# First mixture of a two-block network by pairs of images: 256-slot pieces, two-part gelu, gathers per pair, earlier crossing steps

**Trace summary.** One profiled execution on the slowest core, in us unless ns is written; L12 is line 12 of the kernel. 1 busy time (PEld: TensorE's weight loads), 2 busy tenths in 40 slices (PEclk: granted clock), 3 DMA queues, 4 the chain that ended last, 5 costly groups with the idle time before them and its releaser, 6 DMA issues.

```text
span 423.2 us, 7924 instructions
## 1 busy us (share of the span) xinstructions
PE 333.3 (79%) x3149; PEld 248.6 (59%) x3149; DVE 280.7 (66%) x491; ACT 236.6 (56%) x395; POOL 83.7 (20%) x76
## 2 busy tenths in 40 slices
PE   5999888128769879888889637699995798999923
PEld 2979645112346556556565432488584567999923
DVE  2245885883897688998865586477667965765610
ACT  4399866546756758894566623866545154342400
POOL 0000000000120000067600005760000000678342
PEclk9896898757999989999999957999996699999985
DMA  8992000000001001137320001111000000332421
GB/s 308 411 408 105 0 2 0 0 6 2 2 0 51 27 25 51 40 118 191 103 76 0 26 25 50 51 51 28 26 26 14 25 26 26 88 103 70 123 87 50
DMA packets 25562, 29.83 MB, mean 70 GB/s; under 512 B 2352, under 2 KB 21040, under 8 KB 25520
## 3 DMA queue, kind: packets, MB, share of 16 engines
q1 hardware_dynamic: 22416, 24.01, 17.0%
q0 software_dynamic: 2048, 4.20, 3.8%
q10 hardware_dynamic: 1056, 1.05, 0.8%
HBM read 19.82 MB, written 9.44 MB: 69 GB/s over the span
## 4 chain that ended last, share of the span: by engine, by line
PE 37%; DVE 17%; ACT 9%; issue 5%; DMA 1%; POOL 1%; POOLq 0%; DVEq 0%; ACTq 0%
PE psum L561 8%; PE psum L551 8%; PE psum L573 5%; PE psum L581 4%; PE psum L533 4%; PE psum L634 3%; PE psum L704 2%; ACT H L876 2%; DVE HTF L1253 2%; DVE HTF L1247 2%; DVE HTF L1262 2%; DVE WF L1056 2%; ACT HTF L891 2%; DVE XGF L1157 1%; ACT HTF L882 1%
## 5 line engine op out<-in xcount | busy, mean ns | idle before, releaser
L561 PE MATMUL psum<-WF,HTF 128*128 128x128 f16 x1152 | 84.3, 226 | 19.8 <-DVE HTF L1253 16.5
L561 PEld LDWEIGHTS psum<-WF,HTF 128*128 128x128 f16 x1152 | 74.7, 102 | 41.8 <-DVE HTF L1253 24.2
L551 PE MATMUL psum<-XGF,WF 128*128 128x512 f16 (+1 forms) x384 | 80.3, 335 | 7.5 <-DVE HTF L1262 4.7
L1455 POOL DMA_INDIRECT XC<-y_rows,row x32 | 32.8, 1025 | 208.3 <-DMA y_rows<-YS 199.9
L1262 DVE SCALAR_TENSOR_TENSOR HTF<-psum,HTF 128x512 f16<-128x512 f32 x64 | 43.9, 689 | 37.2 <-ACT HTF L891 37.0
L876 ACT ACTIVATE H<-psum,sm,pre_scale 128x512 f32<-128x512 f32 x64 | 49.3, 774 | 33.3 <-PE psum L551 33.2
L891 ACT ACTIVATE HTF<-psum 128x512 f16<-128x512 f32 x64 | 37.9, 595 | 50.7 <-PE psum L573 28.3
L1253 DVE SCALAR_TENSOR_TENSOR HTF<-H,hid_scale,HTF 128x1024 f16<-128x1024 f32 x32 | 42.5, 1330 | 10.0 <-ACT HTF L882 7.3
L551 PEld LDWEIGHTS psum<-XGF,WF 128*128 128x128 f16 x384 | 34.1, 100 | 20.9 <-DVE HTF L1262 6.2
L846 ACT ACTIVATE XGF<-psum 128x1024 f16<-128x1024 f32 x25 | 25.5, 1021 | 26.6 <-PE psum L533 26.3
L1056 DVE SCALAR_TENSOR_TENSOR WF<-WF,WS 128x512 f16<-128x512 f32 x48 | 35.5, 780 | 4.7 <-ACT WF L792 4.7
(11 more groups left out here) (182 smaller groups left out, 471.6 us busy)
## 6 DMA issues: line engine op xcount, KB each, us to landing
WF<-in_l1w SPq DMA_DIRECT2D x16, 512.0 KB, 15.7
WF<-in_l0w SPq DMA_DIRECT2D x8, 512.0 KB, 11.7
y_rows<-YS SPq DMA_DIRECT2D x16, 256.0 KB, 2.3
y_rows<-YS SPq DMA_DIRECT2D x32, 128.0 KB
X<-in_x ACTq DMA_DIRECT2D x2, 512.0 KB, 5.5
out<-X SPq DMA_DIRECT2D x4, 256.0 KB, 2.2
sm<-in_small SPq DMA_DIRECT2D x1, 638.5 KB, 6.5
cst<-in_const SPq DMA_DIRECT2D x1, 576.0 KB, 8.3
```

Of the source, the lines that this page charges most:

```text
L551: last = mm(psum[:, bank * BANK + k * L.SPU:bank * BANK + (k + 1) * L.SPU], weight(L, e, wp, (st * L.CPS + k) * P), XG[:, xp, u * L.SPU:(u ...
L561: last = mm(psum[:, bank * BANK + t * P:bank * BANK + (t + 1) * P], HT[:, v, hp, ch * L.SPU + t * P:ch * L.SPU + (t + 1) * P], weight(L, e ...
L1455: nc.gpsimd.indirect_dma_start(out=buf[:, j, :], out_offset=None, in_=src, in_offset=bass.IndirectOffsetOnAxis(ap=at[:, j:j + 1], axis=0), ...
```

**Timings so far.**

| what | value |
|---|---|
| median of 3 runs | 427.09 us (425.52 to 427.14) |
| profiled execution, its own time | 425.04 us |
| its span in the trace | 423.2 us |
| TensorE matmul busy | 333.3 us (79%) |
| VectorE busy | 280.7 us (66%) |
| ScalarE busy | 236.6 us (56%) |
| GpSimd busy | 83.7 us (20%) |

**Reference program.**

```python
x = x + _L0_conv_ref(_ln_c(x), ...)          # attention-like mixer
t = _to_tokens(x)
t = t + _L0_ffn_ref(_ln_t(t), ...)           # first mixture, 8 experts:
    # top 2 of x @ gate_w.T, softmax of the two;
    # for e in range(8):
    #     h = gelu(x @ w1[e].T + b1[e]);  y = h @ w2[e].T + b2[e]
    #     out += weight_of_e * y
x = _from_tokens(t, x)
x = x + _L1_conv_ref(_ln_c(x), ...)          # squeeze, 1x1 and 3x3 convolutions
t = _to_tokens(x)
t = t + _L1_ffn_ref(_ln_t(t), ...)           # second mixture, 16 experts, capacity 64 per image
```

**Change tried.** A unit of the first mixture becomes two experts with the 256 slots of one pair of images, so each chunk covers two pieces of 128 hidden values for 256 slots of one expert. The order of work is now group, pair of images, expert. The up product of a chunk is six matmuls of 256 columns in place of three of 512; gelu is two calls of 256 columns, since the bias differs between the pieces; the scaling of a unit's result is two calls of 256. The down product keeps twelve matmuls of 128 columns for each chunk. Results go to one row buffer per pair of images, and the gathers of a pair wait only for that pair's units. The crossing steps of the first group are placed at chunks 40 to 67, and those of the second group at chunks 7, 12 and on of the second mixture. The last five weight loads of the second mixture are issued behind units 12 to 14 of 16, where before they stood behind units 8 to 12.

```diff
@@ -118,7 +118,7 @@
 
         WF = sb("WF", [P, NW + 1, WB])
         W16 = WF[:].bitcast(F16)
-        image_at = sb("image_at", [P, 3, TL])
+        image_at = sb("image_at", [P, 4, TL])
         spare = sb("spare", [P, 4])
         FS = sb("FS", [P, E0 + E1, 2])
         b1s = sb("b1s", [P, 2, E0 * HC])
@@ -263,6 +263,15 @@
         CHUNKS = G * E0 * HC
 
         pair_rows = [y_rows[1][1][0:E1 * P, :], y_rows[2][0][0:E1 * P, :]]
+        PAIR = L0.SPU // 2
+        pair_rows0 = [[rows[0:E0 * PAIR, :] for rows in of] for of in (
+            (y_rows[0][0], y_rows[0][1]), (y_rows[2][1], y_rows[1][1]))]
+
+        def unit0(t):
+            u, st = divmod(t, 2)
+            g, u = divmod(u, 2 * E0)
+            q, e = divmod(u, E0)
+            return g, q, e, st
 
         def with_ticks(mixture, others):
             order = []
@@ -274,14 +283,14 @@
         for b in range(IMG):
             first_others[5 + 4 * b] = [(FIRST_AFTER[b], 1)]
         first_others |= {2: [("gates", 0)], 19: [("gates", 1)], 1: [("hots", 1)]}
-        BACK0 = (49, 54, 55, 56, 57, 58, 59, 60, 61, 62, 63, 65, 67) + (68,) * 9
+        BACK0 = (40, 45, 46, 47, 48, 49, 50, 51, 52, 53, 54, 56, 58, 59, 60, 61, 62, 63, 64, 65, 66, 67)
         for t, name in zip(BACK0, BETWEEN):
             first_others[t] = first_others.get(t, []) + [(name, 0)]
         ORDER0 = []
         for b in range(IMG):
             ORDER0 += [(FIRST_IMAGES[b], 0), (FIRST_AFTER[b], 0)]
         ORDER0 += with_ticks(0, first_others)
-        BACK1 = (8, 10, 11, 12, 14, 15, 16, 18, 19, 20, 21, 22, 24, 25, 26, 27, 28, 29, 29, 30, 30, 31)
+        BACK1 = (7, 12, 13, 14, 15, 16, 17, 18, 19, 20, 21, 22, 24, 25, 26, 27, 28, 29, 29, 30, 30, 31)
         second_others = {1: [("gates", 0)], 7: [("sums", 2)], 35: [("gates", 1)], 54: [("back", 0)]}
         for t, name in zip(BACK1, BETWEEN):
             second_others[t] = second_others.get(t, []) + [(name, 1)]
@@ -356,11 +365,14 @@
                                  YS[:, 0, :].rearrange("p (t d) -> p t d", d=P)).then_inc(o_stored[g], 16)
 
             overflows(sp, overflow_rows)
-            for u in range(G * E0):
-                store_rows(L0, 0, u)
-                k = u - E0
-                if 0 <= k < E1 - EARLY:
-                    sp.dma_start(WF[:, BATCH[2][2] + k, :], l1w[EARLY + k]).then_inc(w_loaded[2], 16)
+            for w in range(G * E0):
+                g, q, e, _ = unit0(4 * w)
+                sp.wait_ge(ys_ready[0], w + 1)
+                sp.dma_start(pair_rows0[g][q][e * PAIR:(e + 2) * PAIR, :].rearrange("(t p) d -> p t d", p=P),
+                             YS[:, w % 2, :].rearrange("p (t d) -> p t d", d=P)).then_inc(ys_stored[0][w % 2], 16)
+                if (g, q) == (1, 1):
+                    for k in range(e, min(e + 2, E1 - EARLY)):
+                        sp.dma_start(WF[:, BATCH[2][2] + k, :], l1w[EARLY + k]).then_inc(w_loaded[2], 16)
             for u in range(E1):
                 store_rows(L1, 1, u)
             for u in range(E1, G * E1):
@@ -562,6 +574,31 @@
                                       HT[:, v, hp, ch * L.SPU + t * P:ch * L.SPU + (t + 1) * P],
                                       weight(L, e, wp, HID + ch * P), start=ch == 0 and t == 0 and n == 0,
                                       stop=ch == HC - 1 and n == 2, skip_group_check=True)
+                return last
+
+            def up_pair0(t):
+                g, q, e, st = unit0(t)
+                pe.wait_ge(w_low, 2 * (e + 1))
+                bank, at = 4 * g + t % 2, (g * E0 + e) * L0.SPU + q * PAIR
+                for k in range(2):
+                    for n, (wp, xp) in enumerate(PARTS):
+                        last = mm(psum[:, bank * BANK + k * PAIR:bank * BANK + (k + 1) * PAIR],
+                                  weight(L0, e, wp, (2 * st + k) * P), XG[:, xp, at:at + PAIR],
+                                  start=n == 0, stop=n == 2)
+                return last
+
+            def down_pair0(t):
+                g, q, e, st = unit0(t)
+                w, part = divmod(t, HC)
+                at = (4 * g + 2 + w % 2) * BANK + part // 2 * PAIR
+                for k in range(2):
+                    for m in range(PAIR // P):
+                        first = part * BANK + k * PAIR + m * P
+                        for n, (hp, wp) in enumerate(PARTS):
+                            last = mm(psum[:, at + m * P:at + (m + 1) * P], HT[:, w % 2, hp, first:first + P],
+                                      weight(L0, e, wp, HID + (2 * st + k) * P),
+                                      start=part == 0 and k == 0 and m == 0 and n == 0,
+                                      stop=st == 1 and k == 1 and n == 2, skip_group_check=True)
                 return last
 
             def up_pair(t):
@@ -609,7 +646,10 @@
                     pe.wait_ge(lo_ready[i], t - LAG[i] + 1)
                     if st == 0 and u >= 2:
                         pe.wait_ge(ys_ready[i], u - 1)
-                    done = down(L, u % L.E, st, u % 2, 4 * (u // L.E) + 2 + u % 2)
+                    if i == 0:
+                        done = down_pair0(t - LAG[0])
+                    else:
+                        done = down(L, u % L.E, st, u % 2, 4 * (u // L.E) + 2 + u % 2)
                     if st == ns - 1:
                         done.then_inc(y_done[i], 1)
                 if i == 1 and t >= CHUNKS // 2:
@@ -623,7 +663,7 @@
                             pe.wait_ge(scale_ready, 2)
                     if t >= 2:
                         pe.wait_ge((gelu_ready, lo_ready[1])[i], t - 1)
-                    up(L, i, t).then_inc(up_done[i], 1)
+                    (up_pair0(t) if i == 0 else up(L, i, t)).then_inc(up_done[i], 1)
 
             def back(i, g, h):
                 pe.wait_ge(diag_ready[g], 2 * (i + 1))
@@ -870,11 +910,15 @@
 
             def gelu_chunk(t):
                 u, ch = t // HC, t % HC
-                g, e, v = u // E0, u % E0, u % 2
-                bank = 4 * g + t % 2
+                v = u % 2
+                g, _, e, st = unit0(t)
+                at = (4 * g + t % 2) * BANK
                 act.wait_ge(up_done[0], t + 1)
-                op(H32[:, ch, :], psum[:, bank * BANK:(bank + 1) * BANK], ACT.Gelu,
-                   bias=s("b1")[:, e * HC + ch:e * HC + ch + 1], scale=pre_scale[:, e:e + 1]).then_inc(gelu_ready, 1)
+                for k in range(2):
+                    col = e * HC + 2 * st + k
+                    last = op(H32[:, ch, k * PAIR:(k + 1) * PAIR], psum[:, at + k * PAIR:at + (k + 1) * PAIR],
+                              ACT.Gelu, bias=s("b1")[:, col:col + 1], scale=pre_scale[:, e:e + 1])
+                last.then_inc(gelu_ready, 1)
                 if ch == HC - 1:
                     act.wait_ge(gelu_ready, t + 1)
                     if u >= 2:
@@ -986,6 +1030,8 @@
             for i, cap in ((0, CAP0), (1, CAP1)):
                 for b in range(IMG):
                     v_.memset(image_at[:, i, b * TPI:(b + 1) * TPI], float(b * cap))
+                    if i == 0:
+                        v_.memset(image_at[:, 3, b * TPI:(b + 1) * TPI], float(b % 2 * cap))
                     if i == 1:
                         v_.memset(image_at[:, 2, b * TPI:(b + 1) * TPI], float(b % 2 * cap))
 
@@ -1186,7 +1232,8 @@
                 top, slot, weight = (choice[:, g, a] for a in range(3))
                 v_.tensor_reduce(slot, by_choice(flat(rt, g, 2, 2, E), E), AX_X, ALU.add)
                 v_.scalar_tensor_tensor(out=rowwise(flat(rt, g, 6, 2, E), E), in0=ids,
-                                        scalar=float(P if i == 1 and g == 1 else L.SPU), in1=rowwise(flat(mk, g, 0, 2, E), E), op0=ALU.mult,
+                                        scalar=float(PAIR if i == 0 and signal else P if (i, g) == (1, 1) else L.SPU),
+                                        in1=rowwise(flat(mk, g, 0, 2, E), E), op0=ALU.mult,
                                         op1=ALU.mult)
                 chained(v_.reciprocal(rs[:, g, 5, :], rs[:, g, 4, :]))
                 v_.tensor_tensor(weight, rs[:, g, 2:4, :], rs[:, g, 5:6, :].broadcast_to([P, 2, TL]), ALU.mult)
@@ -1195,7 +1242,7 @@
                                                in1=weight, op0=ALU.is_lt if i == 0 else ALU.is_gt, op1=ALU.mult)
                 if signal:
                     last.then_inc(rows_ready[g], 1)
-                    rows(L, i + i * g, slot, top, row[:, g], 0, rs[:, g, 6:8, :], chained).then_inc(rows_ready[g], 1)
+                    rows(L, i + i * g if i == 1 else 3, slot, top, row[:, g], 0, rs[:, g, 6:8, :], chained).then_inc(rows_ready[g], 1)
 
             def rows(L, i, slot, top, out, skip, tmp, chained):
                 chained(v_.tensor_scalar(tmp, slot, -1.0 - skip, 0.0, ALU.add, ALU.max))
@@ -1223,7 +1270,16 @@
                 elif i == 1:
                     dve.wait_ge(ys_stored[0][v], 16 * G * E0 // 2)
                 if i == 0:
-                    rows_out0(e, v, bank).then_inc(ys_ready[0], 1)
```

(24 more changed lines are left out.)

**Effect.** The kernel now needs 3.7% more time.

The changed kernel takes 441.49 us (median of 4 runs, 438.82 to 442.81) against 426.3 us before (425.29 to 427.14, 4 runs): ratio 1.0368, 95% interval 1.0314 to 1.0422. It is slower by 3.7%, outside the range that was forecast and on the other side. The profiled execution took 438.82 us, with a span of 436.9 us.

A forecast was written before the change was run, and what follows sets the result against it. The prediction took the kernel to be bound by order, with 25 us of crossing steps exposed. Its terms, -14 + 5 + 1.5 = -7.5 us, gave 419.5 us, range 411 to 428.5.

The forecast's parts named there:

- the crossing would start about 14 us earlier: First group's crossing: per-pair gathers let it begin nine chunks earlier, 14 us at 1.56 us a chunk.
- The price of 1.56 us for a chunk: First mixture, 130 to 150 us: 192 TensorE matmuls, 15 to a chunk, so 12.8 chunks in 20 us.
- chunks would fill the exposed steps: Last crossing steps of the first group, 25 us with hardly a chunk beside them: nine chunks fill them, -14 us.
- the second group's gathers behind the last unit would halve: Behind the first mixture's last unit: gathers take about 9 us in place of about 18, so the gain is kept.
- ScalarE would put 5 us on the path: First mixture's half gelus: 64 chunks add 22 us of ScalarE work, of which 5 us land on the path.
- smaller pieces 1.5: Smaller pieces and later weight loads together: 1.5 us added to the path.
- The size of a half gelu: First mixture's gelu on ScalarE: about 560 ns for a half, two 1120 in place of 774.
- The strongest way to the other side: ScalarE limits the first mixture, 15 us on the path; crossing gives back only 10: about 432 us; any slowdown over 0.5%: 0.17.

**Why the prediction was wrong.**

The main cause: the new places of the crossing steps, which were to save 14 us, cost about 8. With the places of before and all the rest of the change kept, the kernel took 433.18 us (1.0155 times before), against 441.49 with the new places (1.0368 times); the rest of the change, pair units and half gelus above all, makes up the remaining 7 us to the 426.15 of before. In the traces, the new places lengthen the way from the gelu of chunk 39 to the second mixture's first relu from 89.31 to 94.43 us, and the next 32 chunks from 86.36 to 90.05 us.

**That the crossing would start about 14 us earlier** was right: its first step started at 183.2 us in place of 196.3. The price of 1.56 us for a chunk was a little low: of the 192 matmuls it was read from, 16 were dispatch products, which leaves 11.7 chunks in the 20 us, 1.70 us each.

**That chunks would fill the exposed steps** is the step that failed, and with it the sign. The forecast took the 25 us between the last gelu and the second mixture as room into which nine chunks could be put for nothing, and so counted 14 us off the path. But nearly every engine has a part in both a step and a chunk, and takes its program in order: a chunk set between two steps stands in the steps' own chain. The chain of the changed kernel, from the first dispatch product to the second mixture's first product (21.4 us), holds 8.7 us of chunk work: 4.6 on TensorE (0.67 + 1.28 + 0.67 down and 0.67 + 1.29 up), 2.3 on ScalarE and 1.8 on VectorE. The dispatch alone, with its nine steps moved behind all chunks and the early start kept, took 9.9 us from the same product, and that kernel took 435.79 us, 5.7 less than the change; its dispatch began 9.2 us later than in the changed kernel and took 11.5 us less. So the chunks cost no less between the steps than ahead of them, and no time was won. Of the 5.1 us that the new places cost in the first crossing, 3.3 belong to the last nine steps (94.43 against 91.12 us from the gelu of chunk 39 to the first relu); the other 1.8 stay with the early start, which by itself gained nothing.

Part of it is TensorE's clock. Its granted clock was 0.66 between 230 and 250 us and 0.83 between 250 and 270, where the engine stood again and again (3.0 us ahead of the first dispatch product, 2.2 us ahead of the products at 263.27), and chunk work now runs in those stretches: twelve down products took 1.28 us at 264.60, at the lower of its two levels (1.2 GHz), and 0.67 at 274.53, at the higher (2.4 GHz). In the kernel before, the lower level (0.50 from 243 to 260 us) fell where hardly any chunks ran. With the nine steps behind the chunks the granted clock from 255 to 274 us was 1.00.

An estimate from pairs of rows at the two levels (twelve down products 1.28 against 0.67 us, six up products 1.29 against 0.67, eight dispatch products 3.27 against twice 1.04, four 1.33 against 1.04) is that the lower level put 2.7 us on the chain of 21.4, 1.2 of them in its 8.7 of chunk work. Without the lower level and the chunk work the chain would have some 11 us, near the 9.9 of the dispatch alone. From chunk 39's gelu to the first relu the mean granted clock was 0.86 with the new places, 0.90 with those of before and 0.93 with only the nine steps moved behind; that last kernel was still 1.8 us longer there than the one with the places of before, so the clock is not the whole of it. How much of the 3.3 and of the 5.1 us it is was not separated, since no run holds it fixed.

**That the second group's gathers behind the last unit would halve** was right in size (10.1 us, 279.3 to 289.4, against 21.7 us, 256.9 to 278.5), but they did not end earlier. (The forecast spoke of 16 pairs; they are 16 gathers in 8 pairs, and the row of 18.6 us that it read holds half of the gathers of both groups, which comes to the same size.) Since the crossing steps now stand ahead of the last chunks, the last rows were scaled from 275.2 us on, where before it was 253.0. So the second mixture kept no gain: its first 32 chunks took 3.7 us more (90.05 against 86.35). With only the first group's steps put back, 2.4 of the 3.7 were gone; and with them a stall of 3.7 us on VectorE, which the last section shows; the other 1.3 go with the second group's own new places (its add-back at chunks 7 and 12 in place of 8 and 10, and the steps behind it).

**That ScalarE would put 5 us on the path, and smaller pieces 1.5**, 6.5 in all, came out near in size: with all places put back the change cost 7.0 us, and the half gelus alone, on the kernel before, 4.1. In part that is luck. By the traces, which leave out the loading of the inputs, the kernel with the places put back lost 2.3 us up to the gelu of chunk 39, 1.5 from there to the second mixture and 2.2 at the very end, where no gelu runs. The size of a half gelu was met exactly (560 ns), its sum was not: 15.3 us of gelu were added, not 22, because two neighbouring calls overlap (a pair took 1.03 us). From 512 to 256 columns a gelu goes from 774 to 560 ns, which is 0.84 ns for each column and 346 ns that do not shrink with them. The Trainium skill, "ScalarE: Activation LUTs", section "What ACT_TABLE_LOAD costs", gives 0.833 ns for each element, about 280 ns beside it for an instruction with a pointer as bias, and about 93 ns for each pointer operand; this gelu has a pointer for the scale too, so an estimate by that page is 373 ns. The traces agree on the first; on the second they show 346, and the measurement decides.

**The strongest way to the other side** was named as ScalarE holding up the whole first mixture, with a crowded crossing that gives back only 10 us, for 432 us. ScalarE did not hold it up: between 130 and 150 us it was busy for 16.38 of 20 us, where the forecast reckoned 19.3, and TensorE for 18.45. The crossing gave back nothing, and the time came out 9.5 us above that rival.

What stays open: 2 us at the very end. Every kernel with pairs of images needs 25.6 to 25.9 us behind its 63rd relu, the two without 23.7. In the changed kernel the last result waits for a row store of the second mixture that stands in both programs:

```profile
412.53 0.42 DVE YS L1285
...
412.97 3.68 DMA y_rows<-YS
...
416.74 0.43 DVE YS L1285
...
417.19 1.83 DMA y_rows<-YS
```

That store took 3.68 us and the next 1.83. In all six kernels with pairs the first is on the chain, with 3.68 to 4.00 us; in the two without it is not. The cause was not tried.

**What to carry to other kernels.**

An idle stretch in a chain that passes through all engines is no room for other work whose parts run on the same engines in order: ask for each piece that is put in which engine on the chain would have been free at that moment, and count the piece in full where none is. Before an early start is counted as a gain, follow it to the step that releases the next stage, and look at what the moved steps now stand ahead of: here it was the last rows, and with them the next gathers. Undo the placement and the arithmetic of such a change separately; here each was about half of the loss.

**What the runs showed of the hardware.**

A small VectorE instruction on 10 columns took 3.7 us, where its neighbour of the same shape took 0.18. The chain of waits of the changed kernel, and the two instructions of GpSimd that made its diagonals at that time:

```profile
289.35 0.09 DVE WP L1016
289.43 0.02 issue
289.46 3.72 DVE WI L1018
293.18 0.02 issue
293.20 0.18 DVE WI L1019
```

```profile
L1522 POOL TENSOR_TENSOR XN<-cst,gate x1: 1906/1906/1906, 289.4 to 289.4; 128x1024 f32<-128x1024 f32 x1
L1522 POOL TENSOR_TENSOR rt<-cst,gate x1: 1899/1899/1899, 291.2 to 291.2; 128x1024 f32<-128x1024 f32 x1
```

VectorE stood until the second of the two GpSimd instructions, which follow each other without a gap, was done. In the kernel before, the same VectorE instruction started 1.05 us into the second of them and took 0.90 us, again until that one was done; in the four kernels where both were done before it began, it took 0.17. The Trainium skill, "SBUF — State Buffer", section "Who interferes with whom", says that the two engines share a port pair as an exclusive lock, and that a VectorE instruction in a two-port mode and a GpSimd instruction keep each other out, the one that issues first for the whole of its length. The trace agrees in that the GpSimd instruction began first (289.37 against 289.46 us) and VectorE took 3.72 us in place of 0.18; it also shows VectorE kept out over two of them in a row. In which mode VectorE ran no run here shows. Here it cost because the gathers ended later, and GpSimd's diagonals with them, just as VectorE had this instruction ahead of the work on the path: the first 32 chunks of the second mixture took 90.05 us with the stall, and 87.65 with only the first group's steps put back, where it was gone.
